# Adaptive layer norm, Mamba-2 block and LoRA mixture on eight cores: g turned by DMA transposes, a new lead, new orders

### What does this kernel compute?

```python
x = input                                    # (4, 512, 512)
sa, ca, ga, sb, cb, gb = silu(c) @ wmod      # one row of 512 each, per batch
h = layernorm(x) * (1 + ca) + sa
x = x + floor(ga) * attn(h)                  # |ga| at least 0.25
h = layernorm(x) * (1 + cb) + sb
x = x + floor(gb) * ffn(h)                   # base product + LoRA of the 2 best of 8 experts

def attn(h):                                 # 128 heads of 64, state 128, 8 groups, chunk 32
    gate, xBC, dt = split(h @ in_proj_w.T)   # 8192 | 8192 + 2 * 1024 | 128
    xBC = silu(causal_conv4(xBC) + conv_b)
    hs, Bm, Cm = split(xBC)
    y = scan(hs, softplus(dt + dt_bias), -exp(A_log), Bm, Cm) + D * hs
    g = y * silu(gate)
    g = g * rsqrt(mean over each group of 1024 of g*g + eps) * norm_w
    return g @ out_w.T
```

### What was edited?

- g is turned by DMAs. ScalarE copies g to float16 (`g_head`), GpSimd subtracts (`g_rest`), and SyncE issues a transposing DMA for each of the two halves (`turn_g`). The transposes on TensorE, `gT_head` and `gT_rest` are gone. The factor 16 moves into the decays, the skip weights and the eviction of y.
- In the lead the modulation's weights are loaded between the rows of x, the layer norm goes tile by tile, and h is made in two halves, prefix and own tokens, the prefix's low half on GpSimd (`prefix_h_rest`).
- ScalarE's tables are loaded by explicit instructions, with one set for exp and log in the dt stage.
- GpSimd makes the low halves of the pieces o.0.0 to o.0.3, g.0.1.0 and g.0.1.1 (`split_lo_0`): ten halves, each with a scaling ahead of the subtraction.
- The squares write their throw-away output into `gh`, and the skip weights are no longer laid out per token.
- All engines have new orders of calls.

Core of the diff (the orders of the calls, long lists on each engine, are cut to the list of SyncE's first group):

```diff
-    "A.0.0 A.0.1 A.0.2 A.0.3 A.0.4 A.0.5 A.0.6 A.0.7 G.0.0 A.0.8 A.0.9 G.0.1 A.1.0",
-    "G.1.0 A.1.1 A.1.2 A.1.3 G.1.1 A.1.4 A.1.5 A.1.6 A.1.7 A.1.8 A.1.9 A.2.0 G.2.0 G.2.1",
+    "A.0.0 A.0.1 A.0.2 A.0.3 A.0.4 A.0.5 A.0.6 A.0.7 A.0.8 A.0.9 A.1.0 G.0.0 G.0.1 A.1.1 G.1.0 A.1.2 A.1.3 G.1.1",
+    "A.1.4 A.1.5 A.1.6 A.1.7 A.1.8 A.1.9 G.2.0 A.2.0 G.2.1 A.2.1 G.3.0 A.2.2 G.3.1 A.2.3",
     range(6),
-    "G.13.0 A.7.1 A.7.2 A.7.3 G.13.1 A.7.4 A.7.5 A.7.6 A.7.7 A.7.8 G.14.0 A.7.9 G.14.1 G.15.0 G.15.1 FB.0 FB.1")
+    "A.7.4 A.7.5 A.7.6 A.7.7 A.7.8 A.7.9 G.14.0 G.14.1 G.15.0 G.15.1 FB.0 FB.1")
 XFILL = fills(
...
         def wait_split(eng, p):
-            eng.wait_ge(lo_done[p[0]], piece_no(p) + 1)
+            kind = [x for x in POOLP if x[0] == p[0]]
+            if p in kind:
+                eng.wait_ge(lop_done[p[0]], kind.index(p) + 1)
+            else:
+                eng.wait_ge(lo_done[p[0]], piece_no(p) + 1 - sum(piece_no(x) < piece_no(p) for x in kind))
 
         def proj_bank(p):
...
+            def turn_g(T, h):
+                sp.wait_ge(glo_done, 2 * T + h + 1)
+                wait_pos(sp, op_done, T)
+                for src, dst in ((gh, gT_hi), (gl, gT_lo)):
+                    sp.dma_start(dst[:, 4 * h:4 * h + 4, :], src[:, h, :], transpose=True).then_inc(gT_ld[h], 16)
+
```

```diff
             def store_out(i):
                 sp.wait_ge(fo_done, i + 1)
                 sp.dma_start(out[i * P:(i + 1) * P, :], f_o[i]).then_inc(out_st, 16)
 
             load_x(0)
+            load("m", 0, 0)
+            load("m", 0, 1)
             load_x(1)
             load_x(2)
+            load("m", 1, 0)
+            load_conv()
+            load("m", 1, 1)
             load_x(3)
-            load("m", 0, 1)
-            load("m", 0, 0)
-            load("m", 1, 1)
-            load("m", 1, 0)
+            load_dt_weights()
+            load("x", 0, 0)
+            load("x", 0, 1)
             load("g", 0, 0, 0)
-            load("x", 0, 0)
-            load_dt_weights()
-            load_conv()
-            load("x", 0, 1)
-            load("x", 0, 2)
             load("o", 0, 0)
             load("g", 0, 0, 1)
+            load("x", 0, 2)
+            load("o", 0, 1)
+            load("g", 0, 1, 0)
+            load("g", 0, 1, 1)
             load("x", 0, 3)
-            load("g", 0, 1, 0)
-            load("o", 0, 1)
-            load("g", 0, 1, 1)
             load("x", 0, 4)
             store_sums()
             load("x", 1, 0)
             load_decay(0, 0)
             load_decay(0, 1)
+            load_decay(1, 0)
             load("o", 0, 2)
             load("x", 1, 1)
-            load_decay(1, 0)
-            for g in range(5):
-                load("x", g + 1, 2)
-                load("o", g, 3)
-                load_decay(2 * g + 1, 1)
-                load("g", g + 1, 0, 0)
-                load("x", g + 1, 3)
-                load("g", g + 1, 0, 1)
-                load("x", g + 1, 4)
-                load_decay(2 * g + 2, 0)
-                load("g", g + 1, 1, 0)
-                load("x", g + 2, 0)
-                load_decay(2 * g + 2, 1)
-                load("g", g + 1, 1, 1)
-                load("x", g + 2, 1)
-                load_decay(2 * g + 3, 0)
+            load("x", 1, 2)
+            load("o", 0, 3)
+            load_decay(1, 1)
+            load("x", 1, 3)
+            load("x", 1, 4)
+            load("g", 1, 0, 0)
+            load("g", 1, 0, 1)
+            load_decay(2, 0)
+            load("g", 1, 1, 0)
+            load_decay(2, 1)
+            load("x", 2, 0)
+            turn_g(0, 0)
+            load("g", 1, 1, 1)
+            load_decay(3, 0)
+            turn_g(0, 1)
+            turn_g(1, 0)
+            load("x", 2, 1)
+            turn_g(1, 1)
+            load("x", 2, 2)
```

ScalarE:

```diff
@@ -997,6 +1088,7 @@
 
             def decay(T):
                 act.wait_ge(cols_done, 2)
+                nc.scalar.preload_act_table_set("exp_and_others")
                 for h in range(2):
                     d = 2 * T + h
                     act.wait_ge(mask_done, d + 1)
@@ -1005,6 +1097,7 @@
                         c = T // MT * HG + h * HH + k
                         r = A(v, v, ACT.Exp, bias=cols[:, 3 * (T % MT), c:c + 1], scale=-1.0)
                     r.then_inc(ex_done, 1)
+                nc.scalar.preload_act_table_set("silu_and_others")
...
             def squares(T, h):
                 act.wait_ge(gm_done, 2 * T + h + 1)
                 wait_pos(act, rst_done, T - 1)
-                wait_pos(act, sq_done, 2 * T + h)
-                A(junk[:], g_half(T, h), ACT.Square, scale=SQS, accum_out=sumsq[:, T % 2, h:h + 1]).then_inc(sq_done, 1)
-
-            def gT_head(T, h):
-                act.wait_ge(tg_done, 2 * T + h + 1)
-                wait_pos(act, op_done, T)
-                A(gT_hi[:, 4 * h:4 * h + 4, :].rearrange("p c n -> p (c n)"), x_bank(("TG", T, h))[:, :], ACT.Copy, scale=YS).then_inc(gh_done, 1)
+                wait_pos(act, gT_ld[h], 32 * T)
+                A(by(gh[:, h, :].bitcast(BF16), CQ), g_half(T, h), ACT.Square, scale=SQS, accum_out=sumsq[:, T % 2, h:h + 1]).then_inc(sq_done, 1)
+
+            def g_head(T, h):
+                act.wait_ge(sq_done, 2 * T + h + 1)
+                A(by(gh[:, h, :], CQ), g_half(T, h), ACT.Copy).then_inc(gh_done, 1)
 
             def silu_of_c():
+                nc.scalar.preload_act_table_set("silu_and_others")
                 act.dma_start(c_sb[:], c_in).then_inc(c_ld, 16)
                 act.dma_start(small[:, 0:3], small_in).then_inc(small_ld, 16)
                 act.wait_ge(c_ld, 16)
                 A(silu_c[:], c_sb[:], ACT.Silu).then_inc(silu_done, 1)
 
             def prefix_h(k):
-                act.wait_ge(ms_done, 4)
-                act.wait_ge(lnT_done, k + 1)
-                wait_pos(act, hl_done, k - 1)
-                A(z[:, k % 2, 0:PRE], ln_bank[k][:, 0:PRE], ACT.Identity, bias=mod_pre[:, k:k + 1], scale=mod_pre[:, KT + k:KT + k + 1]).then_inc(ha_done, 1)
-
-            def h_head(k):
+                act.wait_ge(ms_done, 2)
+                act.wait_ge(lnT_done, PT)
+                A(h32[:, k, 0:PRE], ln_part(0, k), ACT.Identity, bias=mod_pre[:, k:k + 1], scale=mod_pre[:, KT + k:KT + k + 1]).then_inc(ha_done, 1)
+
+            def prefix_h_head(k):
                 act.wait_ge(ha_done, k + 1)
+                A(hT_hi[:, k, 0:PRE], h32[:, k, 0:PRE], ACT.Copy).then_inc(hhp_done, 1)
+
+            def own_h_head(k):
                 act.wait_ge(hd_done, k + 1)
-                A(hT_hi[:, k, :], z[:, k % 2, :], ACT.Copy).then_inc(hh_done, 1)
+                A(hT_hi[:, k, PRE:L], h32[:, k, PRE:L], ACT.Copy).then_inc(hh_done, 1)
 
             def dt_weights_head():
                 act.wait_ge(wdt_ld, 16)
@@ -1057,6 +1152,7 @@
                 A(hm[1], obank[:, :], ACT.Abs, bias=small[:, 0:1], scale=1.0 / WS).then_inc(dta, 1)
 
             def dt_exp():
+                nc.scalar.preload_act_table_set("natural_log_exp_and_others")
                 A(small[:, 3:4], small[:, 1:2], ACT.Exp).then_inc(dta, 1)
                 act.wait_ge(dta, 2)
                 A(hm[1], hm[1], ACT.Exp, scale=-1.0).then_inc(dta, 1)
@@ -1083,6 +1180,9 @@
...
```

VectorE:

```diff
             def x_skip(g, q):
                 u, n = 2 * g + q // 2, 4 * g + q
                 dve.wait_ge(to_done, n + 1)
-                dve.wait_ge(d_ld, 16)
+                dve.wait_ge(dsk_done, 1)
                 if u >= NGU:
                     b, f = divmod(u - NGU, 2)
-                    dve.wait_ge(tg_done, 2 * (MT * b + MT - 1) + f + 1)
+                    dve.wait_ge(glo_done, 2 * (MT * b + MT - 1) + f + 1)
                     dve.wait_ge(sq_done, 2 * (MT * b + MT - 1) + f + 1)
-                V.tensor_tensor(by(g_sb[:, u % NGU, q % 2].rearrange("p m n -> p (m n)"), HP), by(x_bank(("TO", g, q))[:, :], HP),
-                                spread(dsk[:, n, :], MT * HQ, HP), ALU.mult).then_inc(xd_done, 1)
+                V.tensor_tensor(g_sb[:, u % NGU, q % 2].rearrange("p m (h n) -> p m h n", n=HP), x_bank(("TO", g, q))[:, :].rearrange("p (m h n) -> p m h n", m=MT, n=HP),
+                                dsk[:, HQ * n:HQ * (n + 1)].unsqueeze(1).unsqueeze(3).to_broadcast([P, MT, HQ, HP]), ALU.mult).then_inc(xd_done, 1)
 
             def x_weighted(g, q):
                 h, n = q // 2, 4 * g + q
@@ -1476,17 +1523,12 @@
                 dve.wait_ge(ia_done, 2 * T + h + 1)
                 dve.wait_ge(xd_done, 4 * (T // MT) + 2 * h + 2)
                 v = g_half(T, h)
-                V.scalar_tensor_tensor(v, by(ybank[:, :], CQ), 1.0 / (SS * XS), v, op0=ALU.mult, op1=ALU.add).then_inc(ya_done, 1)
+                V.scalar_tensor_tensor(v, by(ybank[:, :], CQ), YS / (SS * XS), v, op0=ALU.mult, op1=ALU.add).then_inc(ya_done, 1)
 
             def tile_state(g, h):
                 dve.wait_ge(ts_done, 2 * g + h + 1)
                 dve.wait_ge(scl_done, 2 * g + h + 1)
```

(198 more changed lines are left out.)

1593 lines of the change are left out of this document (720 added, 873 removed), and 6 rows, old and new, of tables (PIECES, XFILL).

### Where does the old version spend its time?

The page is one execution under the profiler, slowest core; times in us unless marked ns, Lnnn a source line. Parts: engine busy times, 40 slices in busy tenths (PEclk is TensorE's granted clock), DMA queues, the critical chain, the costliest instruction groups (busy, mean ns, idle before and its releaser), DMA issues.

```text
span 613.0 us, 9728 instructions; the slowest of 8 cores (599.5 to 613.0 us)
## 1 busy us (share of the span) xinstructions
PE 556.0 (91%) x3217; PEld 293.2 (48%) x3217; DVE 554.8 (91%) x789; ACT 461.2 (75%) x838; POOL 282.8 (46%) x222
## 2 busy tenths in 40 slices
PE   0778989999999999999999999999999899978877
PEld 0533535555455545545555555555454455534443
DVE  4889988999999999999999999999998999996753
ACT  0597987689977997699778986897769969593420
POOL 1001348425555266515662666245652685435830
PEclk9788989999999999999999999999999999986978
DMA  8855442364453254334544525343724442632200
GB/s 237 218 169 142 143 137 70 108 236 113 164 163 110 83 175 144 120 137 138 171 138 140 138 104 173 137 138 126 217 77 167 142 145 92 206 127 80 70 1 34
DMA packets 24369, 83.18 MB, mean 136 GB/s; under 512 B 3072, under 2 KB 3584, under 8 KB 24320
## 3 DMA queue, kind: packets, MB, share of 16 engines
q1 hardware_dynamic: 24032, 82.56, 42.6%
q10 hardware_dynamic: 288, 0.00, 0.0%
HBM read 81.90 MB, written 0.66 MB: 135 GB/s over the span
## 4 chain that ended last, share of the span: by engine, by line
PE 47%; DVE 27%; issue 12%; ACT 10%; DMA 3%; SPq 0%; DVEq 0%; ACTq 0%; POOL 0%; POOLq 0%
PE bank L447 11%; PE bank L449 11%; PE bank L448 11%; DVE z L1423 6%; DVE wo_lo L1415 5%; DMA raw<-in_w 3%; DVE wx_lo L1415 3%; PE bank L568 3%; ACT wo_hi L942 2%; DVE dec L1466 2%; PE bank L533 2%; DVE xpre L1430 2%; PE bank L587 2%; PE bank L673 1%; PE bank L554 1%
## 5 line engine op out<-in xcount | busy, mean ns | idle before, releaser
L1423 DVE SCALAR_TENSOR_TENSOR z<-bank,conv_c,z 128x511 f32<-128x511 f32 (+3 forms) x240 | 168.2, 715 | 7.9 <-ACT z L951 6.2
L447 PE MATMUL bank<-hT_hi,wx_hi 128*128 128x512 f16 (+1 forms) x320 | 119.6, 374 | 5.2 <-DVE z L1423 4.9
L449 PE MATMUL bank<-hT_hi,wx_lo 128*128 128x512 f16 (+1 forms) x320 | 119.5, 373 | 0.0
L448 PE MATMUL bank<-hT_lo,wx_hi 128*128 128x512 f16 (+1 forms) x320 | 119.4, 373 | 0.0
L951 ACT ACTIVATE z<-bank,conv_c 128x512 f32<-128x512 f32 x80 | 60.2, 755 | 58.8 <-PE bank L449 58.8
L2278 POOL TENSOR_TENSOR s_lo<-dec,s_hi 128x1024 f16<-128x1024 f32 x32 | 74.8, 2337 | 49.7 <-ACT s_hi L1013 49.7
L2260 POOL TENSOR_TENSOR x_lo<-xdt,x_hi 128x512 f16<-128x512 f32 x32 | 41.5, 1298 | 96.4 <-ACT x_hi L989 96.3
L1006 ACT ACTIVATE dec<-dec,cols 128x128 f32<-128x128 f32 x256 | 76.9, 389 | 0.2
L2285 POOL TENSOR_TENSOR g_sb<-g_sb,yin 128x512 f32<-128x512 f32 x32 | 44.3, 1386 | 52.5 <-DVE yin L1473 35.7
L2266 POOL TENSOR_SCALAR_AFFINE_SELECT dec<-dec 128x1024 f32<-128x1024 f32 x32 | 36.0, 1132 | 62.3 <-DMA dec<-cum_dram 60.9
L1415 DVE SCALAR_TENSOR_TENSOR wo_lo<-raw,nw,wo_hi 128x512 f16<-128x512 f32 x64 | 56.8, 928 | 6.0 <-ACT wo_hi L942 6.0
(11 more groups left out here) (184 smaller groups left out, 1233.3 us busy)
## 6 DMA issues: line engine op xcount, KB each, us to landing
raw<-in_w SPq DMA_DIRECT2D x119, 512.0 KB, 4.8
dec<-cum_dram SPq DMA_DIRECT2D x32, 512.0 KB, 6.6
xpre<-in_x SPq DMA_DIRECT2D x4, 256.0 KB, 3.9
raw<-in_x SPq DMA_DIRECT2D x2, 256.0 KB, 4.2
out<-xc SPq DMA_DIRECT2D x2, 256.0 KB, 2.0
S<-in_wdt SPq DMA_DIRECT2D x1, 256.0 KB, 5.4
raw<-in_w SPq DMA_DIRECT2D x1, 256.0 KB, 2.6
raw<-in_bb SPq DMA_DIRECT2D x1, 256.0 KB, 3.9
```

The costliest lines, as they stand in the source:

```text
L447: mm(out_ap, ah, bh, start=(k == 0), stop=False)
L448: mm(out_ap, ah, bl, start=False, stop=False)
L449: last = mm(out_ap, al, bh, start=False, stop=(k == n_k - 1))
L1423: V.scalar_tensor_tensor(zv, proj_bank(("A", g, j))[:, 0:w - s], conv_w(g, j, 3 - s), zv, op0=ALU.mult, op1=ALU.add).then_inc((t1_done, t2 ...
```

### How long did it take before?

| what | us |
|---|---|
| median of 3 runs | 612.14 (610.11 the lowest) |
| the profiled execution, its own time | 614.82 |
| span of its slowest core, 2 | 613.0 |
| span of the other cores | 599.5 to 606.6 |
| TensorE busy | 556.0 (91%) |
| VectorE busy | 554.8 (91%) |
| ScalarE busy | 461.2 (75%) |
| GpSimd busy | 282.8 (46%) |
| DMA, packets of the queue of SyncE | 42.6% of 16 engines, 82.56 MB |

### Did it help?

New time over old: 1.0156, so slower.

The changed kernel takes 620.1 us (618.9 to 622.1) against 611.1 us (the median with a fourth run). By the means of three runs each (620.3 and 610.8 us) it is 1.0156 times the kernel before, with a 95% interval of 1.0104 to 1.0209. It was forecast at 596 us, in a range of 583 to 613 us. In some executions of any of these kernels the cores of one die ran at a lower granted clock and took longer; ratios, ranges, median spans and the times of the experiments leave them out. One execution says little about the span of a core: the median span over the cores went from 604.7 to 613.1 us.

What follows compares the result with a forecast made beforehand. The prediction took the long middle to be bound by TensorE and VectorE together, and VectorE to be the fuller engine in the lead. It summed 612 - 12 (middle) - 8 (lead) + 4 (tail) = 596 us, range 583 to 613 us.

Steps and rivals of the forecast that it cites:

- The step that failed first: Middle: GpSimd gains 32 subtractions of about 1.3 us, 42 us, on an engine busy for less than half of it.
- the middle's gain of 12 us: Middle: TensorE loses 128 transposes of g, 14 to 19 us over the whole kernel; its share sets a gain of about 12 us.
- priced only in the tail: Tail: the last tiles of g go through two DMAs, each of which may need up to 4.8 us.
- The prediction's rival: One queue: turns waiting for GpSimd hold back loads; 2 us lost per 16 tiles, 628 us; slower by over 2%: 0.11.
- The lead's gain of 8 us: Lead: about 6 us from h and the modulation being ready earlier, and 2 us more from ScalarE's tables.
- VectorE's relief of 11 us: Lead: GpSimd takes eight low halves of wo and two of wg, about 11 us; half, about 6 us, reaches the end.
- the 2 us from ScalarE's tables: Lead: the tables of ScalarE bring 2 us more, beside about 6 us from VectorE's relief.
- The tail's loss of 4 us: Tail: last tiles of g take square, copy, GpSimd subtraction and two DMAs, replacing about 2 us of work; 4 us lost.

### Why was the prediction wrong?

The prediction gave 596 us, in a range up to 613 us, from 12 us gained in the middle, 8 us gained in the lead and 4 us lost in the tail. The kernel took 620.1 us against 611.1 us before. Where the parts are compared below, it is by the time at which the same amount of TensorE's matmuls had been begun in both kernels.

- **The main cause.** The change hands work of TensorE and VectorE to GpSimd and to the DMA queue, and the prediction took GpSimd's part as free, and the DMAs' part as free up to the tail. They cost about 20 us together. With GpSimd's new subtractions of g cut to an eighth of their columns and the transposing DMAs replaced by plain copies of the same bytes, the kernel took 600.5 us instead of 620.1. With only the subtractions cut it took 610.2 us, with only the copies 611.5 us: about 10 and 9 us, and they add up.
- **The step that failed first** said that GpSimd gains 42 us and that this costs nothing, as it is busy for less than half of the middle. Its idle time was real, but its work is not free for VectorE. The low halves of the output weights, subtractions of 128x512 with two inputs in SBUF, took 947 ns before and 1178 ns after. With GpSimd's subtractions cut they took 1051 ns, and the durations of all VectorE instructions fell by 9.6 us in sum, with no instruction of VectorE changed. The kernel before with 32 more subtractions on GpSimd took 632.3 instead of 611.1 us; part of that can be the delay of GpSimd's own next work, which was not separated. VectorE was relieved of 22 us of turned low halves and about 10 us of the first group's weights, yet the durations of its instructions fell only from 604 to 595 us in sum.
- **Not all of this stretch is the new subtractions.** With all of them on VectorE instead, the low halves of the output weights still took 1107 ns, and GpSimd's products with the gate, 1.4 us before, still 1.65 us. In the changed kernel half of the extra time of these low halves stands beside GpSimd's low halves of the scores, which both kernels have: 18.3 us beside them now, 1.2 us before. The new orders of calls did that, and the prediction had no term for it. What it cost in time was not tried.
- What tells this from a slower SBUF in general: the low halves of the output weights during which GpSimd ran nothing took 745 ns before and 741 ns after, and VectorE's instructions with one of their inputs in PSUM kept their duration in every kernel (680 ns for 128x512). One low half that began 0.5 us behind the start of a GpSimd instruction of 2.59 us took 2.62 us and ended 0.5 us behind its end. That looks like waiting, and not like a lower rate. The Trainium skill, "SBUF — State Buffer", section "Who interferes with whom", says that a VectorE instruction with two SBUF inputs contends with a GpSimd instruction that reads SBUF, and that one with at most one SBUF input, outside the modes that use both ports, does not. The traces agree: 1178 against 947 ns with two inputs in SBUF, 680 ns unchanged with one in PSUM.
- **Second failed step: the middle's gain of 12 us was computed from TensorE's transposes alone.** The size would have been about right without the two costs: the kernel with both of them taken away gains 11 us on the kernel before between the end of the lead and the end of the middle. With them the changed kernel loses 3 us there. TensorE's busy time in the stretch from 130 to 205 us fell from 73.3 to 70.5 us: what it no longer did there became idle time.
- **The transposes were priced only in the tail.** They land after 4.1 and 3.3 us (high and low half) where copies of the same bytes need 2.5 and 2.8 us, and occupy the issuing queue for 1.19 and 1.27 us in the median, where copies take 0.47 and 0.60 us. Against the kernel with copies, the changed kernel loses 5 us up to the end of the middle and 4 us more in the tail. Which of the two, the landing or the queue, carries the loss was not separated. The Trainium skill, "Advanced Engine Details and Errata", section "X-Bar Transpose (TRN2)", states that transpose DMAs are as fast as regular ones. These runs differ from that for pieces of 128 KB between SBUF tiles (4.1 against 2.5 us to landing, and 620.1 against 611.5 us for the kernel), and the measurement decides.
- **The prediction's rival, that a turn waiting in the queue for GpSimd holds back the loads behind it,** named the right side, slower, but not the mechanism. The queue waited 12 us in all for GpSimd's low halves of g, 4.3 us at the longest, where the rival had 2 us lost on each of 16 tiles. With plain copies it waited 17 us, and the kernel was 8.6 us faster: those 8.6 us are the price of transposes against copies at the same places in the queue.
- **The lead's gain of 8 us did not come: it is a loss of 3 us.** The step failed that half of VectorE's relief of 11 us there reaches the end. With the ten low halves that had gone to GpSimd back on VectorE the kernel took 619.7 and 620.1 us, so that the move is worth nothing where it was put. GpSimd needs 6.4 us for two halves that VectorE makes in 1.5 us, and beside them a low half of VectorE took 2.01 instead of 1.21 us. VectorE is as full from 40 to 55 us as before (14.05 of 15 us), but less so from 20 to 40 us (13.7 against 16.2 us). All kernels with the new lead were 1 to 3 us behind at its end. Which part of the new lead does that was not taken apart, and the 2 us from ScalarE's tables were not tried alone.
- **The tail's loss of 4 us was right in size:** measured 5 us. It is made as the prediction said, by the longer way of the last tiles: with copies the tail lost 1 us, with the subtractions cut 2 us, and with both nothing.

### What carries over to other kernels?

Before work is moved to an idle GpSimd, look whether its new instructions read SBUF while the full engine, VectorE, runs instructions with two SBUF inputs; then count what those will lose. Here the kernel got about 10 us faster when 29 us of GpSimd's 43 us of subtractions were taken away. The move can still be a good bargain (the same 32 subtractions on VectorE cost 18 us more), but it is not the whole relief. When orders of calls change, look again at which instructions of the two engines now stand side by side. When an engine's work is turned into DMAs, price them over the whole run, not only where the last one stands on the path: 64 transposes of 128 KB cost 9 us here, more than half of it before the tail.

### What did the runs show of the hardware that was not expected?

- A VectorE instruction with two SBUF inputs can take three and a half times its time beside GpSimd: the low half of the output weights (128x512) took 735 ns at the least and 2621 ns at the most in one trace, the latter beside a single GpSimd instruction of 2.59 us that had begun 0.5 us before it. With GpSimd idle none took more than 754 ns.
- A DMA transpose of a 128x512 float16 tile from SBUF to SBUF occupied the issuing queue for 1.19 to 1.27 us in the median (2.42 us at the most), against 0.47 to 0.60 us for a plain copy, and the kernel's queue had 58848 packets with transposes, 33248 with copies.
- One extra subtraction of 1.5 us on GpSimd for each half of a token tile, 48 us in all on an engine that was idle for 54% of the span, lengthened the kernel by 21 us.
